# Order and queues of the first loads in a fused recurrent layer on eight cores

**Profiler page.** One profiled execution on the slowest core, in us unless ns is written; L12 is line 12 of the kernel. 1 busy time (PEld: TensorE's weight loads), 2 busy tenths in 40 slices (PEclk: granted clock), 3 DMA queues, 4 the chain that ended last, 5 costly groups with the idle time before them and its releaser, 6 DMA issues.

```text
span 389.1 us, 6371 instructions; the slowest of 8 cores (387.5 to 389.1 us)
## 1 busy us (share of the span) xinstructions
PE 370.1 (95%) x1918; PEld 169.8 (44%) x1918; DVE 254.9 (65%) x428; ACT 131.9 (34%) x180; POOL 65.4 (17%) x131
## 2 busy tenths in 40 slices
PE   3599699999999999999999999999999999999994
PEld 1464344444444444444444444444444444444442
DVE  3467787877877877877877878656666444433343
ACT  2424454444334334335433344422222321122220
POOL 2613322132132133121122122001000000000000
PEclk9999999999999999999999999999999999999999
DMA  6999999869969876979368417993800345545412
GB/s 213 171 204 225 230 224 259 217 108 176 186 147 184 205 143 155 203 154 187 89 129 159 83 27 134 200 254 73 183 2 2 84 150 145 162 140 171 150 63 82
DMA packets 32154, 59.05 MB, mean 152 GB/s; under 512 B 17904, under 2 KB 18160, under 8 KB 29808
## 3 DMA queue, kind: packets, MB, share of 16 engines
q0 software_dynamic: 4320, 25.17, 37.1%
q1 hardware_dynamic: 11664, 29.37, 23.2%
q10 hardware_dynamic: 16128, 4.03, 7.6%
HBM read 73.50 MB, written 6.29 MB: 205 GB/s over the span
## 4 chain that ended last, share of the span: by engine, by line
PE 86%; DMA 8%; DVE 2%; POOL 1%; issue 1%; ACT 1%; DVEq 0%; POOLq 0%; ACTq 0%; SPq 0%
PE pv L292 35%; PE pk L292 25%; PE pk L390 11%; PE pr L292 11%; DMA w_kvr<-w 3%; DMA xbuf<-x 3%; PE pm L305 2%; PE pt L286 1%; DMA outr<-x 1%; DVE s_st L420 1%; ACT xn L563 1%; POOL s_rstd L694 1%; POOL s_nmr L697 0%; DVE y_sb L545 0%; POOL s_vep L691 0%
## 5 line engine op out<-in xcount | busy, mean ns | idle before, releaser
L292 PE MATMUL pk<-xnt,w_kvr 128*128 128x512 bf16 (+1 forms) x528 | 121.5, 373 | 2.7 <-DMA w_kvr<-w 2.4
L292 PE MATMUL pv<-xnt,w_kvr 128*128 128x512 bf16 (+1 forms) x528 | 121.3, 373 | 0.0
L484 DVE TENSOR_TENSOR_SCAN y_sb<-s_dec,carry,kv_sb 128x512 f32<-128x512 f32 x64 | 82.2, 1285 | 5.5 <-DVE kv_sb L477 0.5
L292 PEld LDWEIGHTS pk<-xnt,w_kvr 128*128 128x128 bf16 x528 | 49.6, 98 | 63.3 <-issue 11.1
L292 PEld LDWEIGHTS pv<-xnt,w_kvr 128*128 128x128 bf16 x528 | 51.5, 98 | 58.6 <-issue 0.3
L477 DVE TENSOR_TENSOR kv_sb<-k_sb,pv 128x512 f32<-128x512 f32 x64 | 44.0, 688 | 41.0 <-PE pv L292 39.4
L594 ACT COPY k_sb<-pk 128x512 f32<-128x512 f32 x64 | 37.5, 585 | 76.4 <-PE pk L292 75.5
L390 PE MATMUL pk<-xnt,w_m 128*128 128x512 bf16 x192 | 45.4, 379 | 0.0
L292 PE MATMUL pr<-xnt,w_kvr 128*128 128x512 bf16 x192 | 45.4, 379 | 0.0
L292 PE MATMUL pv<-outr,w_o 128*128 128x512 bf16 (+1 forms) x192 | 44.5, 375 | 0.0
L626 ACT ACTIVATE k_sb<-pk,s_bias 128x512 f32<-128x512 f32 x24 | 16.5, 689 | 62.4 <-PE pk L390 62.4
(11 more groups left out here) (55 smaller groups left out, 184.3 us busy)
## 6 DMA issues: line engine op xcount, KB each, us to landing
wst<-wsel POOLq DMA_DIRECT2D x16, 1024.0 KB, 10.0
outr<-x SPq DMA_DIRECT2D x20, 512.0 KB, 7.4
w_kvr<-w POOLq DMA_DIRECT2D x12, 512.0 KB, 19.2
xbuf<-x SPq DMA_DIRECT2D x12, 512.0 KB, 9.2
xbuf<-xt SPq DMA_DIRECT2D x24, 256.0 KB, 3.3
yt<-kv_sb SPq DMA_DIRECT2D x12, 256.0 KB, 2.1
yt<-y_sb SPq DMA_DIRECT2D x11, 256.0 KB, 2.4
w_o<-wo POOLq DMA_DIRECT2D x2, 1024.0 KB, 13.6
```

The costliest lines, as they stand in the source:

```text
L292: mm = e.matmul(bank[:, lo:hi], weights[:, base + db * P: base + (db + 1) * P], moving[:, db * CH + lo: db * CH + hi], start=(db == 0), st ...
L484: e.tensor_tensor_scan(out=y_sb[n % 2][:, 1:1 + CH], data0=s_dec[:, eb:eb + 1].broadcast_to((P, CH)), data1=kv_sb[n % 2][:], initial=carry ...
```

**Starting point.**

| what | value |
|---|---|
| median of 3 runs | 393.74 us (393.46 to 400.5) |
| span of the profiled execution, slowest core (core 1, odd) | 389.1 us |
| spans of the even cores 0, 2, 4, 6 | 387.5, 388.1, 387.5, 388.4 us |
| spans of the odd cores 1, 3, 5, 7 | 389.1, 388.1, 387.9, 387.5 us |
| granted TensorE clock, any core | 0.996 to 1.000 of full |
| TensorE busy on core 1 | 370.1 us (95%) |
| VectorE, ScalarE, GpSimd busy on core 1 | 254.9, 131.9, 65.4 us |
| TensorE's share of the chain that ended last | 86% (DMA 8%) |

**Computes.**

```python
xn = _layernorm(x, axis=-1)
k = jnp.einsum('bsd,ed->bse', xn, Wk)
v = jnp.einsum('bsd,ed->bse', xn, Wv)
r = jax.nn.sigmoid(jnp.einsum('bsd,ed->bse', xn, Wr))
kv = k * v
decay = jnp.exp(-jnp.exp(time_decay)); eu = jnp.exp(time_first)
def step(state, kv_t):                     # scanned over the 4096 tokens
    wkv = state + eu * kv_t
    return decay * state + kv_t, wkv
s = einsum('bsd,ed->bse', r * wkv_seq, Wo)
g = silu(einsum('k,kod,bsd->bso', weights, W[ids], xn) + einsum('k,ko->o', weights, b[ids]))
return x + s * g
```

**Patch.** Weight block 0 is issued by GpSimd without waiting for any row. Rows 2 to 8 move from SyncE to GpSimd's queue and have semaphores of their own, so that they and all weight blocks are issued in one sequence on that queue, one for each half; SyncE keeps rows 0 and 1, and row 9 onward, which now start only when row 8 has landed. In FIRST each of the four blocks for r moves ahead of one kv block (kv0, kv1, r0, kv2, r1, kv3, kv4, r2, kv5, kv6, r3, kv7). The statistics of tiles 4 to 8 (in FIRST also 9) are taken one or two slots later (`near`), and in FIRST tile 7 is normalized at the end of slot 6 and transposed behind the product v of slot 7 rather than behind k.

```diff
-FIRST = Half(0, 5, 2, 3, 6, KV[0:3] + R[0:1] + KV[3:4] + R[1:2] + KV[4:6] + R[2:3] + KV[6:8] + R[3:4],
-             [2, 4, 6, 7, 7], list(range(12, 38, 2)) + [44, 52, 60], [32, 36],
+FIRST = Half(0, 5, 2, {4: 2, 5: 2, 6: 2, 7: 1, 8: 1, 9: 2}, 6,
+             KV[0:2] + R[0:1] + KV[2:3] + R[1:2] + KV[3:5] + R[2:3] + KV[5:7] + R[3:4] + KV[7:8],
+             list(range(12, 38, 2)) + [44, 52, 60], [32, 36],
-SECOND = Half(5, 3, 3, 3, 2, KV + R, [1, 2, 3, 4, 5],
+SECOND = Half(5, 3, 3, {4: 2, 5: 2, 6: 2, 7: 2, 8: 2}, 2, KV + R,
+    def stats_tiles(self, slot):
+        return [t for t in range(TPC, self.tiles())
+                if tr_slot(t) - self.near.get(t, LEAD) == slot]
...
-                if n == LATE - 1:
+                if n == LATE - 1 and m < 0:
                     normalize(LATE)
...
     def load_rows(e, t, at):
-        e.dma_start(out=row_buf[at], in_=d_x[t * P:(t + 1) * P, :]).then_inc(q_x[at], 16)
+        e.dma_start(out=row_buf[at], in_=d_x[t * P:(t + 1) * P, :]).then_inc(
+            q_xg[t] if t in POOL_ROWS else q_x[at], 16)
...
-        for t in range(TPC, half.tiles()):
+        rows_landed(e, half, N_ROWS - 1)
+        for t in range(N_ROWS, half.tiles()):
             before = half.rows_before(t)
-            if before is None:
-                e.wait_ge(q_w[half.x_after[t - TPC]], 16)
-            else:
-                e.wait_ge(a_norm, max(before, t - LOOKAHEAD) + 1)
-                e.wait_ge(q_x[half.rows_at(t)], 16 * half.rows_use(before))
+            e.wait_ge(a_norm, max(before, t - LOOKAHEAD) + 1)
+            rows_landed(e, half, before)
             load_rows(e, t, half.rows_at(t))
...
     def gpsimd_opening(e):
         e.memset(s_half[:], -0.5).then_inc(g_half, 1)
+        parity = e.partition_id() % 2
+        load_w(e, 0)
+        load_rows(e, 2, 2)
+        load_rows(e, 3, 3)
+        load_w(e, 1)
         e.wait_ge(g_half, 1)
-        e.wait_ge(q_x[0], 16)
-        load_w(e, 0)
         scale_and_shift(e, 0)
-        load_w(e, 1)
         scale_and_shift(e, 1)
         load_w(e, 2)
+        return parity
+
+    def gpsimd_first_loads(e):
+        load_w(e, 3)
         scale_and_shift(e, 2)
+        load_w(e, 4)
+        scale_and_shift(e, 3)
+        load_w(e, 5)
+        load_rows(e, 4, 4)
+        load_w(e, 6)
+        load_rows(e, 5, 5)
+        load_w(e, 7)
+        load_w(e, 8)
+        load_rows(e, 6, 6)
+        load_w(e, 9)
+        load_w(e, 10)
+        load_rows(e, 7, 7)
+        load_w(e, 11)
+        load_rows(e, 8, 8)
+
+    def gpsimd_second_loads(e):
         load_w(e, 3)
+        scale_and_shift(e, 2)
+        load_rows(e, 4, 4)
         scale_and_shift(e, 3)
-        for i in range(4, N_W):
+        load_w(e, 4)
+        load_rows(e, 5, 5)
+        load_w(e, 5)
+        load_rows(e, 6, 6)
+        load_w(e, 6)
+        load_rows(e, 7, 7)
+        load_w(e, 7)
+        load_rows(e, 8, 8)
+        for i in range(NB, N_W):
             load_w(e, i)
...
             load_rows(e, 0, 0)
             load_rows(e, 1, 1)
-            e.wait_ge(q_x[0], 16)
-            load_rows(e, 2, 2)
-            load_rows(e, 3, 3)
             either(e, sync_program)
```

More of the change, by code:

```diff
@@ L32 @@
 LATE = 2 * TPC - 1
+LEAD = 3
+POOL_ROWS = range(2, N_ROWS)
 C_TDEC, C_TFIR, C_SELW, C_SELP, C_BSEL, C_MASK = 0, 8, 16, 24, 26, 90
@@ L41, with __init__ @@
 class Half:
-    def __init__(self, n_warm, n_main, transfers_from, lead, ring_from, weights, x_after, mix_slots,
+    def __init__(self, n_warm, n_main, transfers_from, near, ring_from, weights, mix_slots,
                  wo_slots, ahead, rest):
@@ L52, in __init__ @@
         self.transfers_from = transfers_from
-        self.lead = lead
+        self.near = near
         self.ring_from = ring_from
         self.weights = weights
-        self.x_after = x_after
         self.mix_at = {slot: u for u, slot in enumerate(mix_slots)}
@@ L108, in rows_use @@
     def rows_use(self, t):
+        if t in POOL_ROWS:
+            return 0
         return 1 if t < N_ROWS else 1 + self.rows_use(self.rows_before(t))
@@ L207, in build_program @@
     q_x = [sem(f"q_x{i}") for i in range(N_ROWS)]
+    q_xg = {t: sem(f"q_xg{t}") for t in POOL_ROWS}
     q_w = [sem(f"q_w{i}") for i in range(N_W)]
@@ L351, in tensor_program @@
                     product(pk[n % 2], w_kvr, kv * W_POS, rows).then_inc(t_k, 1)
-                    if n == LATE:
+                    if n == LATE and m < 0:
                         transposes(LATE, pm[:].bitcast(BF16), pm[:].bitcast(BF16))
@@ L355, in tensor_program @@
                     product(pv[n % 2], w_kvr, kv * W_POS + D, rows).then_inc(t_v, 1)
+                    if n == LATE and m >= 0:
+                        transposes(LATE, pm[:].bitcast(BF16), pm[:].bitcast(BF16))
                 if m >= 0:
@@ L415, in stats @@
         def stats(t):
-            e.wait_ge(q_x[half.rows_at(t)], 16 * half.rows_use(t))
+            rows_landed(e, half, t)
             if t >= 2:
@@ L503, in vector_program @@
                         in1=r_sb[n % 2][:], op=ALU.mult).then_inc(v_outr, 1)
-                t = tile_at(n + half.lead, half.tiles())
-                if t is not None:
+                for t in half.stats_tiles(n):
                     stats(t)
@@ L608, in scalar_program @@
                 t = tile_at(n + 1, half.tiles())
-                if t is not None and t != LATE:
+                if t is not None and (t != LATE or m >= 0):
                     normalize(t)
@@ L636, in load_rows, with rows_landed @@
     def load_rows(e, t, at):
-        e.dma_start(out=row_buf[at], in_=d_x[t * P:(t + 1) * P, :]).then_inc(q_x[at], 16)
+        e.dma_start(out=row_buf[at], in_=d_x[t * P:(t + 1) * P, :]).then_inc(
+            q_xg[t] if t in POOL_ROWS else q_x[at], 16)
+    def rows_landed(e, half, t):
+        if t in POOL_ROWS:
+            e.wait_ge(q_xg[t], 16)
+        else:
+            e.wait_ge(q_x[half.rows_at(t)], 16 * half.rows_use(t))
     def sync_program(e, half):
@@ L724, in load_mix @@
             e.dma_start(out=wst[u % 2][:], in_=d_wsel[u]).then_inc(q_mix[u % 2], 16)
+        if half is FIRST:
+            gpsimd_first_loads(e)
+        else:
+            gpsimd_second_loads(e)
         e.wait_ge(t_warm, 1)
         for n in range(NB * half.n_chunk + len(half.ahead)):
-            t = tile_at(n + half.lead, half.tiles())
-            if t is not None:
+            for t in half.stats_tiles(n):
                 scale_and_shift(e, t)
@@ L774, in _ @@
         def _(e):
-            gpsimd_opening(e)
-            either(e, gpsimd_program)
+            parity = gpsimd_opening(e)
+            with e.If(parity == 1):
+                gpsimd_program(e, SECOND)
+            with e.Else():
+                gpsimd_program(e, FIRST)
     es.close()
```

**After the run.** The kernel now needs 1.2% more time.

The changed kernel took 396.62 us (396.08 to 399.3) against 393.46 us of the kernel before; the ratio is 1.0115, with a 95% interval of 1.0086 to 1.0144. It is slower by 1.15%, about 4.5 us; the two medians are 3.2 us apart. In some executions of some of these kernels one core or the cores of one die run several per cent longer at a lower granted clock: medians and ranges include them, ratios, intervals and mean spans leave them out.

What follows compares the result with a forecast made beforehand. TensorE was taken to bound the kernel, with only opening idle time to win: odd cores 5.1 - 1.3 - 1.2 = 2.6 us, even cores 4 to 5 us, odd cores setting the end; forecast 391.0 us, 388.6 to 393.4.

Steps and rivals of the forecast that it cites:

- TensorE bounds the kernel: Whole kernel: TensorE sets the time, so the change can only win idle time of the opening.
- a change in the first 70 us is carried to the end: After the opening: the gain is carried to the end, since TensorE is dense behind it; no separate size.
- TensorE hardly waits after about 50 us: Both halves after about 50 us: TensorE hardly waits, so only idle time of the opening can be won.
- the waits for weight blocks would go: Odd core's first and third products: waits of 1.24 and 0.94 us go; even core's 3.9 us is for r blocks.
- a gain of 4 to 5 us: Even cores: 4 to 5 us won from blocks of r and kv blocks arriving in order; odd cores then set the end.
- the later statistics of tile 7: Odd core, tile 7: statistics a slot later, behind scan, statistics, scaling and normalization; about 1.2 of 1.58 us waiting stays.
- the term: Odd core: about 1.2 us of the wait for tile 7 stays and is taken off the 5.1 us.
- Block 0 issued at the start: Opening: odd core's weight waits go, and rows 4 to 7 land some microseconds earlier.
- row 1 landing 1 to 1.5 us later: Opening: block 0 moves beside rows 0 and 1, delaying row 1, tile 1 and the first product; 1.3 us taken off.
- The way to the other side that was named: Even cores' opening: heavier early traffic delays VectorE's start and rows 0 and 1 by 4 to 5 us; time about 395 us.
- the 2.6 us forecast: Odd core's net gain: 5.1 us of waits, less 1.3 for later row 1 and 1.2 for tile 7.

**Why the prediction was wrong.**

The forecast was 391.0 us (388.6 to 393.4), a small gain; the changed kernel took 396.62 us against 393.46 us.

The main cause: the change also takes the layer norm statistics of tiles 4 to 9 one or two slots later, and these no longer reach TensorE in time. With them put back to three slots ahead, and all else of the change kept, the kernel took 391.87 us, ratio to before 0.9978 (0.9951 to 1.0005), against 1.0115 (1.0086 to 1.0144) with the change whole. With the later statistics, and the later transposition of tile 7 that goes with them, as the only edit of the kernel before it took 393.84 us, ratio 1.0033 (1.0011 to 1.0056): there TensorE still waited for weight blocks, and waited 2.36 to 2.62 us for tile 7 in place of 4.18 us.

Point by point:

- That TensorE bounds the kernel and that a change in the first 70 us is carried to the end was right. On core 0 the changed kernel was 6.03 us behind at 77.80 us and 6.0 us behind at the end. Only the remark that TensorE hardly waits after about 50 us was loose: on the even core 0 a wait of 1.11 us for a block of r stood at 60.59 us before.
- That the waits for weight blocks would go was right: on core 0 the 3.9 us before product r and the 1.3 us before product k are gone. The even core was level with before at slot 7 (62.69 against 62.76 us), since its late first product (22.31 against 18.41 us) had eaten what these waits gave.
- The step that failed: the forecast gave the even cores a gain of 4 to 5 us. It priced the later statistics of tile 7 on the odd half alone, at 1.2 us, and not on the even half, where they move by two slots, to the end of slot 6. There the chain is statistics at 65.69, scaling until 68.95, normalization at 69.10 and transposition at 70.49 us, and TensorE had nothing to do from 66.3 us. The wait was 4.18 to 4.20 us on all four even cores, and the lower clock behind it cost 1.69 us more on core 0. With the statistics of tile 7 alone taken one slot earlier the wait was 0.57 us, the even cores' mean span fell from 393.8 to 387.8 us, and the kernel took 394.67 us, ratio 1.0052 (1.0023 to 1.0081). The gain of 4 to 5 us itself was not there either: with all statistics back at three slots the even cores' mean span was 387.6 us, against 387.3 us before.
- On the odd cores the term was mis-sized. The forecast left 1.2 us of waiting for tile 7 and put nothing for tiles 4, 5 and 6, whose statistics also come a slot later; it was 1.74 us, and tiles 4, 5 and 6 added 1.06, 0.22 and 0.44 us, 3.46 us in all. A slot of this half has but two products there, 2 x 1.73 us, and two such slots did not hold the chain. That it is the chain and not the data shows in the figures being the same within 0.02 us on all odd cores, and in their coming with the old order of loads as well (there one of the sixteen figures, 0.79 us, was another). With all statistics taken three slots ahead only 0.3 us stayed, and the odd cores' mean span was 387.8 us (391.4 us in the changed kernel, 389.1 us before).
- "Block 0 issued at the start" was over-stated. GpSimd sat idle for 2.8 us on core 1 and 3.8 us on core 0 ahead of it, where the program has only the read of the core's number (no run takes that read away), and block 0 came 1.9 to 3.5 us earlier than before, not at the start. On the odd cores the first product came later by 0.3 to 2.6 us; the forecast took off 1.3 us for this, which was about the middle, but by luck: its reason, row 1 landing 1 to 1.5 us later, showed on core 7 alone. On cores 1, 3 and 5 the statistics of tile 1 began at 7.46 to 7.82 us, against 7.42 to 7.65 us before. What came late there were the rows of tile 2: VectorE waited 0.57 to 1.39 us for them ahead of its copy of tile 1, on which the first product waits. The early block 0 does this: with rows 2 and 3 issued by SyncE again behind row 0 and only block 0 early, VectorE waited 0.56 to 2.40 us for tile 2 on all four odd cores; with block 0 behind row 0 as well, it waited on one of them alone, for 0.83 us.
- The way to the other side that was named, a later start on the even cores, happened, and for the reason given: ScalarE began there at 14.4 to 15.2 us, not 9.5 to 9.9, and at 9.0 to 10.4 us once the early block and rows waited for row 0. As it was written, it ate what the even cores won. But it was not what made the kernel slower than before: with all statistics three slots ahead the even cores' mean span was 387.6 us with the late start in it, and 389.3 us with the opening of before.

Where the expected gain went: with the late statistics taken out, the new order leaves a gain of 0.2% (0.9978, an interval that just reaches 1) and not the 0.7% forecast. By mean spans the odd cores won 1.3 us (389.1 to 387.8 us) of the 2.6 us forecast, and the even cores nothing. The trace shows one more loss beside the late start: on GpSimd the scaling of tiles 2 and 3 now stands behind the branch between the halves, and GpSimd sat idle there for 4.2 to 5.8 us on the even cores. TensorE then waited up to 2.96 us for tile 2 in the changed kernel, and 6.41 us on core 2 with all statistics three slots ahead and the opening of before. Putting that scaling ahead of the branch was not tried, so its worth is open.

**What to carry to other kernels.**

A schedule's lead has to be measured against the slot that it must hold: add up the chain from statistics to transposition and compare it with TensorE's work in the slots between, for each half and each kind of slot, from the time at which VectorE gets to it. The chain here takes 4.80 us, and it began 0.6 us before TensorE ran out of work. Waits hide each other: the same late preparation cost TensorE 2.4 us while it also waited for weights and 4.18 us once it did not, so two parts of a change are to be priced together. And a parameter that moves an engine off the critical path closer to its deadline deserves as much of the forecast as the headline of the change.

**What the hardware showed.**

- An idle stretch can cost TensorE twice. After waits of 4.18 to 4.20 us the granted clock was 0.94 over the stretch from 60 to 90 us on all four even cores and 1.00 in the kernel before; products r and k took 1.69 us longer on core 0. After waits of 2.36 to 2.62 us, with the later statistics alone on the kernel before, it was 0.94 on cores 0 and 6 and 1.00 on cores 2 and 4.
- A branch can cost microseconds. GpSimd's idle time behind its last instruction ahead of the branch, in the changed kernel on core 6:

```profile
14.25 0.61 POOL L719 DMA_DIRECT2D w_kvr<-w  x1 [0.15 <-issue]
20.61 0.54 POOL L719 DMA_DIRECT2D w_kvr<-w  x1 [5.74 <-issue]
```

  The releaser is "issue", so the profile sees no semaphore behind these 5.74 us. They are not the queue's refusing a block either, as far as the odd cores show: there, in the first arm of the branch, the same two blocks are issued back to back, on core 1 at 10.87 us in 1.15 us for both. The page "Runtime: NRT & Kernel Launch" of the Trainium skill says in its section "Instruction fetch mechanics" that a taken branch to a target outside the loaded pages has to wait for a DMA fetch of the code. The traces agree with it as far as they go: the wait of 4.2 to 5.8 us stands at the branch and on the even cores only, whose program is the second arm, and at its own branch VectorE starts at 9.0 to 10.8 us there and at 3.5 to 4.0 us on the odd cores. No run here loads the code apart from the other traffic.
- The first instructions of ScalarE on the even cores moved with the early traffic: 9.5 to 9.9 us before, 14.4 to 15.2 us in the changed kernel, with block 0, rows 2 and 3 and block 1 issued at once (11.8 to 15.8 us in two more runs with this opening), 12.2 to 14.1 us with block 0 alone issued at once, 9.0 to 11.1 us with none.
